# A four-layer attention kernel: softmaxes held in PSUM, low halves of weights on GpSimd, bias columns and latent masks written elsewhere

**Profiler page.** The page is one execution under the profiler, slowest core; times in us unless marked ns, Lnnn a source line. Parts: engine busy times, 40 slices in busy tenths (PEclk is TensorE's granted clock), DMA queues, the critical chain, the costliest instruction groups (busy, mean ns, idle before and its releaser), DMA issues. The chain is left out here.

```text
span 261.9 us, 5135 instructions; the slowest of 8 cores (255.9 to 261.9 us)
## 1 busy us (share of the span) xinstructions
PE 218.8 (84%) x2060; PEld 192.2 (73%) x2060; DVE 171.4 (65%) x311; ACT 130.5 (50%) x241; POOL 92.0 (35%) x72
## 2 busy tenths in 40 slices
PE   0697767998999999979869999899875879777595
PEld 0576737798999999759769899769754666555495
DVE  1499996836598868790486876326168776875261
ACT  2239714646758366706608547478357113631450
POOL 3142659340615133933124083542270059101100
PEclk9999997999999999988979999999998899999599
DMA  6987264219976604542241322200000000000001
GB/s 156 304 279 241 86 240 160 81 54 312 311 198 256 209 18 141 161 166 82 83 160 38 126 83 79 83 3 0 1 3 0 3 4 0 3 0 6 0 0 40
DMA packets 9598, 27.28 MB, mean 104 GB/s; under 512 B 1667, under 2 KB 2917, under 8 KB 9318
## 3 DMA queue, kind: packets, MB, share of 16 engines
q1 hardware_dynamic: 9142, 26.34, 30.9%
q10 hardware_dynamic: 432, 0.61, 0.8%
HBM read 26.67 MB, written 0.28 MB: 103 GB/s over the span
## 5 line engine op out<-in xcount | busy, mean ns | idle before, releaser
L317 POOL TENSOR_TENSOR g_w_lo<-g_w_raw,g_w_hi 128x1024 fp32r<-128x1024 f32 x24 | 60.1, 2512 | 90.7 <-ACT g_w_hi L599 90.7
L599 ACT ACTIVATE g_w_hi<-g_w_raw 128x1024 fp32r<-128x1024 f32 x40 | 41.4, 1060 | 2.1 <-PE psum L389 1.9
L757 DVE TENSOR_TENSOR g_w_lo<-g_w_raw,g_w_hi 128x1024 fp32r<-128x1024 f32 x12 | 21.3, 1776 | 7.6 <-ACT g_w_hi L599 7.5
L406 PE MATMUL psum<-g_w_hi,first_ot_hi 128*128 128x256 f32 x80 | 23.4, 292 | 0.0
L406 PE MATMUL psum<-g_w_hi,first_ot_lo 128*128 128x256 f32 x80 | 22.5, 281 | 0.0
L406 PE MATMUL psum<-g_w_lo,first_ot_hi 128*128 128x256 f32 x80 | 22.5, 281 | 0.0
L376 PE MATMUL psum<-first_feat_hi,g_w_hi 128*128 128x256 f32 x80 | 17.6, 303 | 2.4 <-DVE g_o_const L898 1.9
L621 ACT ACTIVATE first_q_sb<-psum,g_cols 128x256 f32<-128x256 f32 x32 | 13.1, 470 | 12.5 <-PE psum L376 12.5
L872 DVE SCALAR_TENSOR_TENSOR first_ot_lo<-psum,g_cols,first_ot_hi 128x256 fp32r<-128x256 f32 x32 | 13.4, 477 | 7.7 <-ACT first_ot_hi L716 7.7
L376 PE MATMUL psum<-first_ctx_hi,g_w_hi 128*128 128x256 f32 x64 | 13.9, 300 | 4.5 <-DVE g_values_place L839 2.2
L376 PE MATMUL psum<-first_feat_lo,g_w_hi 128*128 128x256 f32 x80 | 16.6, 290 | 0.0
(11 more groups left out here) (220 smaller groups left out, 562.7 us busy)
## 6 DMA issues: line engine op xcount, KB each, us to landing
g_w_raw<-in_stream SPq DMA_DIRECT2D x40, 512.0 KB, 4.0
first_v_spread<-v_rows SPq DMA_DIRECT2D x2, 1024.0 KB, 6.1
g_wq<-in_wq SPq DMA_DIRECT2D x2, 256.0 KB
g_wo<-in_wo SPq DMA_DIRECT2D x2, 256.0 KB
first_ctx_tok<-in_ctx_tok ACTq DMA_DIRECT2D x1, 256.0 KB, 5.1
g_x_res<-in_x_tok SPq DMA_DIRECT2D x1, 256.0 KB, 4.9
first_w<-in_w SPq DMA_DIRECT2D x1, 256.0 KB, 7.3
g_ctx_f<-in_ctx_f ACTq DMA_DIRECT2D x1, 256.0 KB, 9.8
```

Source lines behind the costliest of these rows:

```text
L317: pool.tensor_tensor(lo, G.w_raw[:, n % RAW_RING, :], hi.bitcast(F32), ALU.subtract).then_inc(G.low_by_pool, 1)
L406: mm = pe.matmul(o_ps[:, p, :], x, w, start=False, stop=final)
L599: act.activation(halves(n)[0], G.w_raw[:, n % RAW_RING, :], ACT.Copy).then_inc(G.w_high, 1)
L757: dve.tensor_tensor(lo, G.w_raw[:, n % RAW_RING, :], hi.bitcast(F32), ALU.subtract).then_inc(G.low_by_vector, 1)
```

**Old kernel.**

| what | value |
|---|---|
| time, median of 3 runs | 264.09 us (263.86 to 264.33) |
| span of the profiled execution, slowest core | 261.9 us |
| spans of the eight cores | 255.9 to 261.9 us |
| mean granted TensorE clock, the two dies | 0.961, 0.970 |
| PE busy | 218.8 us (84%) |
| DVE busy | 171.4 us (65%) |
| ACT busy | 130.5 us (50%) |
| POOL busy | 92.0 us (35%) |

**Computes.**

```python
# layer 0: features on channels, normalized, one softmax of 256 x 256 per batch
Mn = conv1x1(Wn, bn, inorm(x)); Mm = conv1x1(Wm, bm, inorm(ctx))
A = softmax(einsum('bct,bcs->bts', Mn, Mm))
x = conv1x1(Wo, bo, einsum('bcs,bts->bct', conv1x1(Wl, bl, ctx), A)) + x
# layer 1: twice, 16 heads of 128, each with one more key and value (bias_k, bias_v)
h = layer_norm(x) * scale + offset
kh = concat([(ctx @ wk + bk), bias_k]); vh = concat([(ctx @ wv + bv), bias_v])
weights = softmax((h @ wq + bq) kh^T / sqrt(128)); x = x + (weights vh) @ wo + bo
# then x = x + gelu(layer_norm(x) @ w_fc1 + b_fc1) @ w_fc2 + b_fc2
# layer 2: grouped attention (32 query heads, 8 key heads of 8), then a layer norm with gamma, beta
# layer 3: latents x attend to concat([ctx, x]) with a mask on the context, 16 heads of 16;
#          rmsnorm, an MLP (tanh gelu), and the latents are added
```

**Change tried.** Layer 1's softmax stays in PSUM: the subtraction, the exponential and the sum work on `s_two` in place, the buffer `soft` is gone, and the next scores wait for `prob_ready` where they waited for `shifted`. Layer 0's exponential is written back to PSUM too, and its scaling reads PSUM. All low halves but that of block 0 are GpSimd's, and so is the subtraction of the value rows. The bias keys of the first attention are copied once for all heads, early; those of the second are copied by ScalarE. The product for layer 0's bias column moves from the first step to the one of the values, so the first step doesn't wait for `cols`, which is loaded after `ctx_f`. In the last phase the masks of the first latent pair are written during the layer norm, in front of the transposes of its output; for that the latent keys and values get other banks, and ScalarE's exponential of unit 4 comes after the second pair's projections are moved.

```diff
...
 SCALAR_STEPS = [("l0_mix", 0, 0), ("l0_mix", 0, 1), ("high", 0, 1), ("l0_scores", 0, 0), ("keys", 0, 0), ("l0_scores", 0, 1), ("high", 0, 2), ("keys", 0, 1),
                 ("high", 0, 3), ("l0_turn", 0, 0), ("l0_turn", 0, 1), ("high", 0, 4), ("keys", 0, 2), ("high", 0, 5), ("high", 0, 6), ("high", 0, 7),
                 ("normed", 0, 0), ("high", 0, 8), ("keys", 0, 3), ("features", 0, 0), ("high", 0, 9), ("rows", 0, 0), ("high", 0, 10)] + LATER
-VECTOR_STEPS = [("l0_weights", 0, 0), ("l0_mix", 0, 0), ("l0_mix", 0, 1), ("split", 0, 0), ("low", 0, 0), ("parts", 0, 0), ("l0_scores", 0, 0), ("l0_scores", 0, 1),
+VECTOR_STEPS = [("l0_weights", 0, 0), ("l0_mix", 0, 0), ("l0_mix", 0, 1), ("split", 0, 0), ("low", 0, 0), ("l0_scores", 0, 0), ("l0_scores", 0, 1),
                 ("l0_scale", 0, 0), ("keys", 0, 0), ("l0_scale", 0, 1), ("l0_values", 0, 0), ("keys", 0, 1), ("l0_turn", 0, 0), ("l0_turn", 0, 1),
-                ("low", 0, 3), ("keys", 0, 2), ("l0_out", 0, 0), ("l0_out", 0, 1), ("norm", 0, 0), ("low", 0, 6), ("values", 0, 0), ("keys", 0, 3),
-                ("features", 0, 0), ("values", 0, 1), ("low", 0, 9), ("values", 0, 2), ("values", 0, 3), ("rows", 0, 0)] + LATER
-POOL_STEPS = [("low", 0, 1), ("low", 0, 2), ("open_masks", 0, 0), ("low", 0, 4), ("low", 0, 5), ("norm", 0, 0), ("low", 0, 7), ("low", 0, 8), ("low", 0, 10)] + LATER
+                ("keys", 0, 2), ("l0_out", 0, 0), ("l0_out", 0, 1), ("norm", 0, 0), ("values", 0, 0), ("keys", 0, 3),
+                ("features", 0, 0), ("values", 0, 1), ("values", 0, 2), ("values", 0, 3), ("rows", 0, 0)] + LATER
+POOL_STEPS = [("parts", 0, 0), ("low", 0, 1), ("low", 0, 2), ("low", 0, 3), ("open_masks", 0, 0), ("low", 0, 4), ("low", 0, 5), ("norm", 0, 0), ("low", 0, 6), ("low", 0, 7),
+              ("low", 0, 8), ("low", 0, 9), ("low", 0, 10)] + LATER
 WEIGHTED = ("keys", "values", "queries", "outputs", "up", "down")
 BLOCKS = [s for s in STEPS if s[0] in WEIGHTED]
...
 FILLS = [(s, u) for s in STEPS if s[0] in PROJECTED for u in range(2)]
 FILL = {f: n for n, f in enumerate(FILLS)}
 RAW_RING, RING, AHEAD = 6, 5, 3
-SPLIT_BY_VECTOR = [n % 3 == 0 and n < len(BLOCKS) for n in range(len(STREAM))]
+SPLIT_BY_VECTOR = [n == 0 for n in range(len(STREAM))]
 COLS = {}
...
         k_sb, v_sb = shaped(G.keys_place[:, :], (P, H1, NB, KP)), shaped(G.values_place[:, :], (P, NG, PAIRS, HG * K1))
         k2_sb, own2, own4 = m.sb("k2_sb", [P, TOK]), m.sb("own2", [P, 16]), m.sb("own4", [P, 4])
         q_sb, prob, pt = m.sb("q_sb", [P, 2, HG, TOK]), m.sb("prob", [P, 2, HG, 2, T]), m.sb("pt", [P, 2, HG, 2, PAIRS, T])
-        soft = m.sb("soft", [P, 2, 2, HG, KP])
+        prob0_t1 = m.sb("prob0_t1", [P, 2, 2, D])
         rmax, rsum, rinv = (m.sb(n, [P, 2, HG]) for n in ("rmax", "rsum", "rinv"))
         act_hi, act_lo = (t[:, :, :, :].rearrange("p s h n -> p (s h) n") for t in (ot_hi, ot_lo))
...
         o_ps = m.ps("o_ps", (P, PAIRS, D))
         c_bank = [c_ps[:, 2 * n:2 * n + 2, :, :, :].rearrange("p h r u t -> p (h r u t)") for n in range(2)]
         t_bank, o_bank = t_ps.rearrange("p h r t -> p (h r t)"), o_ps.rearrange("p r d -> p (r d)")
-        weight_ps = shaped(s_bank[0][:, 0:2 * P], (P, 2, P))
+        weight_ps, bias_ps = s_bank[0][:, 0:P], t_bank[:, 0:1]
         mix_ps = [[bank[:, 0:D] for bank in two] for two in (c_bank, (t_bank, o_bank))]
         y_ps, o0_ps = shaped(o_bank, (P, PAIRS, 2, P)), [t_bank[:, 0:D], o_bank[:, 0:D]]
         s0_ps = [[shaped(bank, (P, 2, D)) for bank in two] for two in (s_bank, c_bank)]
-        prob0_ts = [prob0_t, shaped(soft.rearrange("p s u h k -> p (s u h k)")[:, 0:4 * D], (P, 2, 2, D))]
+        prob0_ts = [prob0_t, prob0_t1]
         f_ps, feat_ps = ([bank[:, at] for bank in (t_bank, s_bank[0])] for at in (slice(0, TOK), slice(TOK, 2 * TOK)))
         w0_in, x_in, ctx_in, ctxf_in, cols_in, rows_in = m.sem_list(
...
                         low(NBLOCK[step] + AHEAD)
                     if step[0] == "low":
                         low(step[2])
+                    if step[0] == "parts":
+                        pool.wait_ge(v_in, 16 * HG)
+                        pool.tensor_tensor(v_parts[:, 0, :], v_parts[:, 0, :], v_parts[:, 1, :], ALU.subtract).then_inc(v_apart, 1)
                     if step == ("open_masks", 0, 0):
                         pool.wait_ge(mix_psum, PAIRS)
...
                         wait_moved(pe, ("queries", a, g), u)
                         wait_moved(pe, ("keys", a, g), u)
                     if n:
-                        pe.wait_ge(shifted, n)
+                        pe.wait_ge(prob_ready, n)
                     for h in range(HG):
                         for r in range(PAIRS):
                             for u in range(2):
...
                 def l0_weights():
                     pe.wait_ge(w0_in, 16)
-                    pe.wait_ge(cols_in, 16)
-                    pe.matmul(weight_ps[:, 0, :], w0[:, 2, :], w0[:, 3, :], start=True, stop=True)
-                    pe.matmul(weight_ps[:, 1, 0:1], w0[:, 3, :], col(G, "bias0", 2), start=True, stop=True).then_inc(w_vo_psum, 1)
+                    pe.matmul(weight_ps, w0[:, 2, :], w0[:, 3, :], start=True, stop=True).then_inc(w_vo_psum, 1)
                 def l0_mix(p):
                     pe.wait_ge(normed0_done, 2 * p + 2)
...
                     pe.wait_ge(ctx_in, 16)
                     for p in range(PAIRS):
                         for sh in range(2):
-                            mm = pe.matmul(y_ps[:, p, sh, :], ctx_tok[:, p, sh * P:sh * P + P], w_vo[:, :], start=True, stop=True)
-                    mm.then_inc(y_psum, 1)
+                            pe.matmul(y_ps[:, p, sh, :], ctx_tok[:, p, sh * P:sh * P + P], w_vo[:, :], start=True, stop=True)
+                    pe.wait_ge(cols_in, 16)
+                    pe.matmul(bias_ps, w0[:, 3, :], col(G, "bias0", 2), start=True, stop=True).then_inc(y_psum, 1)
                 def l0_turn(p):
                     pe.wait_ge(prob0_done, p + 1)
...
                     act.wait_ge(fill_psum, f + 1)
                     if a:
                         act.wait_ge(s_psum, g + 1)
+                    if a:
+                        act.activation(k_sb[:, HG * g:HG * (g + 1), :, T:KP], col(G, "bias_k", H1 + HG * g, HG).unsqueeze(2).unsqueeze(3).to_broadcast([P, HG, NB, 1]), ACT.Copy)
                     for i in range(2):
                         h = HG * g + i
                         last = act.activation(turned_batches(k_sb[:, h, :, 0:T]), from_places(fill_ps[f % 2][:, i * TOK:(i + 1) * TOK]),
...
                 act.dma_start(ctx_tok[:, :, :], A["ctx_tok"]).then_inc(ctx_in, 16)
+                act.dma_start(G.ctx_f[:, :, :], A["ctx_f"]).then_inc(ctxf_in, 16)
                 act.dma_start(G.cols[:, :], A["cols"]).then_inc(cols_in, 16)
-                act.dma_start(G.ctx_f[:, :, :], A["ctx_f"]).then_inc(ctxf_in, 16)
                 act.wait_ge(one_made, 1)
                 act.activation(ones[:, :], one[:, :], ACT.Copy).then_inc(ones_rounded, 1)
...
                     if kind == "scores":
                         j = NG * a + n
                         act.wait_ge(shifted, j + 1)
-                        act.activation(soft[:, j % 2, :, :, :], soft[:, j % 2, :, :, :], ACT.Exp, scale=q_scale).then_inc(exp_done, 1)
+                        act.activation(s_two, s_two, ACT.Exp, scale=q_scale).then_inc(exp_done, 1)
                     if kind == "turn":
                         j = NG * a + n
                         act.wait_ge(t_psum, j + 1)
...
                         for b in range(2):
                             act.wait_ge(max0_done, 2 * n + b + 1)
                             for th in range(2):
-                                act.activation(prob0[:, n, b, th, :], s0_ps[n][b][:, th, :], ACT.Exp, bias=nmax0[:, n, b, th:th + 1],
+                                act.activation(s0_ps[n][b][:, th, :], s0_ps[n][b][:, th, :], ACT.Exp, bias=nmax0[:, n, b, th:th + 1],
                                                accum_out=sum0[:, n, 2 * b + th:2 * b + th + 1]).then_inc(exp0_done, 1)
                     if kind == "l0_turn":
                         act.wait_ge(t0_psum, 2 * n + 1)
...
                         if a:
                             dve.wait_ge(s_psum, n + 1)
-                        dve.wait_ge(cols_in, 16)
-                        dve.tensor_copy(k_sb[:, HG * n:HG * (n + 1), :, T:KP], col(G, "bias_k", a * H1 + HG * n, HG)
-                                        .unsqueeze(2).unsqueeze(3).to_broadcast([P, HG, NB, 1]))
                         f = FILL[step, 1]
                         dve.wait_ge(fill_psum, f + 1)
                         for h in range(HG * n + 2, HG * n + 4):
...
                                 last = dve.tensor_scalar(turned_batches(k_sb[:, h, :, 0:T])[:, u], fill_ps[f % 2][:, at:at + P].rearrange("p (r t) -> p r t", t=T),
                                                          col(G, "bk", a * H1 + h), None, ALU.add)
```

(39 more changed lines are left out.)

**After the run.** The edit saved 6.8% of the run time.

The changed kernel takes 245.96 us (median of 4 runs, 245.79 to 246.24) against 264.21 us of the kernel before in the same runs: ratio 0.9317, interval 0.9295 to 0.9339, so 18 us or 6.8% less. The forecast of 255.3 us had the direction; its range, 250.5 to 260.5 us, ends 4.5 us above the measured time. Some executions of the kernels here ran in a slower state, with one die at a lower clock; the medians and ratios leave them out.

What follows compares the result with a forecast made beforehand. TensorE was taken to bound most of layers 0 and 1; 8.8 us of holes plus 1.5 us of masks made 10.3 us, of which 8.8 was kept: 264.1 - 8.8 = 255.3 us, range 250.5 to 260.5.

Steps and rivals of the forecast that it cites:

- the early holes: TensorE's waits in the first 41 us, behind keys, scaling and values: 1.6, 1.3 and 1.5 us expected to go.
- the keys: TensorE's wait behind the keys: 1.6 us expected to go.
- the scaling: TensorE's wait behind the scaling of layer 0: 1.3 of 1.5 us expected to go.
- the values: TensorE's wait behind the values: 1.5 of 2.2 us expected to go.
- Holes in the second attention: TensorE's waits before the transposes at L458 and behind o_const: about 2.9 of 3.7 and 1.5 of 1.9 us expected to go.
- The part kept back: Of 10.3 us together, some goes to the next wait (norm chain, ScalarE's weight conversion), so 8.8 us was kept.
- The latent masks: Masks (1.19 us of TensorE) move into the layer norm's wait; second half's no longer wait for the exponential: 1.5 us gained.
- The strongest way to slower: Eleven more GpSimd subtractions, 26 us; late low halves halt TensorE in keys and values: 268 us if half exposed; slower 0.04.
- scores now wait for the normalized probabilities: Scores' new wait was to cost nothing, since the transposes ahead of them already wait for the normalized probabilities.

**Why the prediction had the direction and missed the size.**

Two steps of the forecast failed: it had no term for TensorE's clock, which gave 4.6 us, and it priced the early holes at 4.4 us, where 6.75 us went.

The main cause of the measured 18 us: VectorE works through one queue in order, and in the kernel before there stood in front of the results that TensorE waits for the low halves, the value rows, the bias copies and softmax work that reads SBUF, much of it stretched by GpSimd's subtractions. The change took them off VectorE or let them read PSUM. With these put back together the kernel took 263.3 us, 17.5 us more by the ratios; put back one by one the low halves cost 5.7 us, the softmaxes 0.4 and the small copies 1.6, 7.7 us in all. The other 9.8 us are their interaction: late instructions stand behind each other in one queue, meet a GpSimd subtraction that they would have missed, and make TensorE's holes long enough to lower its clock as well.

Both the hold and the queue can be read off the kernel before:

```profile
16.02 2.47 DVE L804 TENSOR_TENSOR first_v_parts<-first_v_parts 32x128 f32<-32x128 f32 x1
...
23.85 3.75 DVE L930 TENSOR_SCALAR first_prob<-first_prob,first_inv 128x256 f32<-128x256 f32 x4
...
29.98 5.72 POOL L317 TENSOR_TENSOR g_w_lo<-g_w_raw,g_w_hi 128x1024 fp32r<-128x1024 f32 x2 [2.52 <-ACT g_w_hi L599]
...
30.42 3.03 DVE L757 TENSOR_TENSOR g_w_lo<-g_w_raw,g_w_hi 128x1024 fp32r<-128x1024 f32 x1
33.38 2.37 DVE L792 COPY g_keys_place<-g_cols 128x16 f32<-128x16 f32 x1
...
111.79 3.32 DVE L757 TENSOR_TENSOR g_w_lo<-g_w_raw,g_w_hi 128x1024 fp32r<-128x1024 f32 x1
...
129.00 1.23 DVE L757 TENSOR_TENSOR g_w_lo<-g_w_raw,g_w_hi 128x1024 fp32r<-128x1024 f32 x1 [3.42 <-ACT g_w_hi L599]
...
131.10 1.87 DVE L866 TENSOR_TENSOR first_prob<-first_soft,first_rinv 128x512 f32<-128x512 f32 x1
```

The hold is enough for the hole of 1.90 us before the second attention's queries: the low half in front of `g_o_const` (at 111.79 us) took 3.32 us instead of 1.23, 2.09 us more. It is not enough for the longest hole, 2.87 us. There the low half (at 129.00 us) was not held (1.23 us), but VectorE sat idle for 3.42 us until ScalarE had made the high half, with the softmax's sum behind it; only the scaling after the sum was held (1.87 us instead of 0.69). In the changed kernel, which has no low half there, the sum began 0.66 us after the subtraction of the maximum:

```profile
114.38 0.70 DVE L857 TENSOR_REDUCE first_rsum<-psum 128x8 f32<-128x520 f32 x1 [0.66 <-ACT psum L704]
```

So a low half on VectorE costs by its own length, by the wait for its high half and by GpSimd's hold. No run here takes these three apart.

The value rows (32 x 128) took 2.47 us on VectorE beside GpSimd and 0.27 us on the three cores where they came first, and 0.44 us on GpSimd after the change; the four scalings of layer 0 took 1.14 us free and 3.75 us held; the copy of 16 elements took 0.17 or 2.37 us. In the changed kernel the same scalings read PSUM: 1.66 us for four, slower than the free SBUF form (0.48 against 0.35 us each) and the same in both places, also beside a GpSimd subtraction. The Trainium skill, page "SBUF — State Buffer", section "SBUF: two separate sides", says that VectorE and GpSimd share one pair of SBUF ports, that a VectorE instruction in a two-port mode or with two SBUF inputs competes for it with GpSimd, and that whichever starts first has it for the whole instruction while the other blocks. The traces agree: what was held is subtractions of two SBUF tensors and copies or scalings from SBUF to SBUF, by up to 2.6 us, where one GpSimd subtraction is 2.4 us. Away from GpSimd's subtractions no low half, bias copy or softmax scaling took over 0.1 us more than its shortest time, on any core of the kernels before and after and of those with parts put back. Reductions from SBUF (0.69 us) and scalings that read PSUM were never stretched.

Point by point:

1. Holes in the first 41 us. The forecast took 1.6 us at the keys, 1.3 at the scaling and 1.5 at the values, 4.4 us. The stretch gave 3.75 + 3.95 = 7.7 us, less 0.95 us for a later start: 6.75 us. It left out a hole of 1.72 us before the second keys, put down to ScalarE; that move stood behind the exponentials, these behind the maxima, and these behind the value rows held for 2.47 us. (On the three cores where the value rows took 0.27 us this hole is missing.) The releaser named in the list of waits was only the last link of a VectorE chain.
2. Holes in the second attention. Forecast 2.9 + 1.5 = 4.4 us; measured 3.05 + 2.15 = 5.2 us. Right mechanism and near the size.
3. TensorE's clock. The forecast had no term for it. This is the largest miss: three half-clock stretches behind the holes of 2.16, 1.90 and 2.87 us went away with them, 1.53 + 1.50 + 1.58 = 4.6 us on the slowest cores (the other cores before had one to three such stretches in the first phase, none after). They stood in the PEclk row and in the clock by windows of the kernel before. The Trainium skill, page "TensorE: Matmul & The Clock Gate", Part 1, says that the gate lets the array run at full or half rate by how busy it has been. The trace agrees: behind the three holes the granted clock was 0.50 to 0.52, before them 1.00. With a hole of 2.0 us put into the changed kernel on purpose, four of eight cores fell to half clock, and 0.9 us did it on none.
4. The part kept back. The forecast took 1.5 us off its sum for gains handed to the next wait. None was, in the first phase: after the holes closed TensorE found work at every point, and 1.3 us before the last norm (0.8 before) is all that grew.
5. The latent masks: forecast 1.5 us. The traces have 0.99 + 0.90 = 1.9 us at the two latent scores, the second of them on every core. But the last 20 us gave 1.0 us back, since a half-clock stretch of the same length (6.8 us) fell more into the last MLP: from its first product to the result products it took 8.45 us, 7.35 before. With all but the masks and the order of loads undone the ratio was 0.9978 (0.9950 to 1.0005): in the time this part is not shown to give anything.
6. The strongest way to slower, GpSimd falling behind with eleven more subtractions of 2.39 us: no wait of TensorE for any of them appears, although GpSimd was busy for 15.8 of the 16 us from 30 to 46 us. Being three blocks ahead was enough. That scores now wait for the normalized probabilities did cost nothing, as forecast.

The sum: 6.75 + 5.2 + 4.6 + 1.9 less 1.2 us in small losses is 17.2 us, the difference of the spans, where the forecast had 4.4 + 4.4 + 0 + 1.5 less 1.5 = 8.8 us.

**What to carry to other kernels.**

When a VectorE instruction between SBUF operands takes several times its shortest duration, see what GpSimd ran at that moment, and price the whole queue behind it, not the hole that the list of waits names; then either take such work off VectorE or let it read PSUM. See also whether an instruction in that queue waits for another engine while ready work stands behind it, as the low half that waited 3.42 us for ScalarE. Parts that sit in one in-order queue should be undone together as well as one by one: here the sum of the single parts was 7.7 us of 17.5. And look at the granted clock behind each hole near 2 us or longer, since closing it may give back 1.5 us more on the cores that it slowed.

**What the runs showed of the hardware that was not expected.**

- A VectorE copy of 128 x 16 f32 took 0.17 us or, beside a GpSimd subtraction of 128 x 1024, up to 2.37 us; the hold lasted about as long as GpSimd's instruction (2.39 us). Which of the two comes first can differ from core to core: before, the value rows took 2.47 us on five cores and 0.27 us on three. GpSimd is held too: its subtraction that began beside VectorE's took 3.17 us.
- The same hole of 2.0 us lowered TensorE's clock on four cores of eight and left it at 1.00 on the other four; each lowered stretch in the first phase cost 1.5 to 1.6 us. Over the kernels with parts put back and the kernel before, the lower clock followed the 2.87 us hole on 16 cores of 16, the 1.90 us hole on 19 of 32 and a 1.7 us hole on 2 of 16.
- Layer 0's scaling cost more from PSUM (0.48 us) than free from SBUF (0.35 us), and still the PSUM form was the better one beside a busy GpSimd. For layer 1's, 0.69 us either way, PSUM costs nothing.
